# A fused attention and ternary-FFN layer: weights as 8-bit integers read as floats, stored in pairs by SyncE; the fill plan of slots 17 to 48 laid out anew

### Which function is being tuned?

```python
scores = 30 * tanh((q @ k.T / 8) / 30)          # mask: j <= i and j > i - 1024
x = layernorm(x + softmax(scores) @ v @ Wo.T)
def quantize(W):
    gamma = mean(abs(W))
    return clip(round(W / (gamma + 1e-5)), -1, 1)
h = relu(x @ quantize(W1).T + b1)               # W1: 4096 x 1024
x = layernorm(x + h @ quantize(W2).T + b2)      # W2: 1024 x 4096
```

### Which lines change?

- GpSimd's last step of the quantization writes +64, 0 or -64 as 8-bit integers, whose bits read as FP8 are +2, 0 and -2, instead of bf16 +1, 0, -1. To make up for the two factors of 2, norm1 multiplies by 0.25 and b1 by 0.5.
- The 64 stores that GpSimd issued, which cast bf16 to FP8 on the way, become 32 stores of two passes each, issued by SyncE without a cast.
- Wo, which eight GpSimd DMAs cast from DRAM to DRAM, is now staged: SyncE loads it, GpSimd casts it, SyncE stores it.
- The plan: eight q items move from slots 28 to 31 to slots 19 to 22; Wo of block 0 takes slots 24 to 27, two to a slot; st1 of block 0 moves from slot 29 to 28; the second threshold moves from slot 40 to 42; the later feed-forward runs begin at slots 66 and 88 instead of 67 and 89. The aux work is packed anew.

```diff
@@ -112,9 +113,9 @@
 
-THR1_AT, THR2_AT = 18, 40
+THR1_AT, THR2_AT = 18, 42
 COST = {"gamma": 1.25, "cast1": 0.5, "center": 0.8, "rstd1": 3.4, "norm1": 0.8, "scale1": 0.8}
-ROOM = (2.6, 3.8, 1.3)
+ROOM = (2.0, 2.0, 0.4)
 EARLY = [("norm1", k, dc) for k in range(1, NBLK) for dc in range(DCH)]
@@ -129,20 +130,18 @@
     held = q_items(4, 1) + q_items(5, 1)
-    for n, slot in enumerate((25, 25, 25, 26, 26, 26, 27, 27)):
-        fill[slot].append(("wo", 0, n))
-    fill[28] += held[0:2]
-    fill[29] += held[2:4] + [("st1", 0, 0), ("st1", 0, 1)]
-    fill[30] += held[4:6]
-    fill[31] += held[6:8]
-    spread(fill, 32, 2, f1_items(0))
+    spread(fill, 24, 2.0, wo_items(0))
+    for n in range(4):
+        fill[19 + n] += held[2 * n:2 * n + 2]
+    fill[28] += [("st1", 0, 0), ("st1", 0, 1)]
+    spread(fill, 32, 2.0, f1_items(0))
     fill[THR2_AT].append(("gam", 1, 0))
...
     spread(fill, 48, 2.1, first, (58, 62))
-    spread(fill, 67, 3.3,
+    spread(fill, 66, 3.3,
            f1_items(1)[:6] + [("st2", 0, 0), ("st2", 0, 1)] + f1_items(1)[6:]
@@ -151,7 +150,7 @@
             + f2_items(3, 0, 8) + [("st2", 3, 0), ("st2", 3, 1)])
-    spread(fill, 89, 4, late)
+    spread(fill, 88, 4.0, late)
 
@@ -189,10 +188,10 @@
     aux[2] += [("gamma", 0, 0), ("gamma", 1, 0)]
-    pack(3, [("gamma", i, 0) for i in range(2, 32)])
+    pack(3, [("gamma", i, 0) for i in range(2, 32)], 2.0)
     aux[THR1_AT].append(("thr", 0, 0))
     for n, i in enumerate(range(32, NPASS)):
-        pack(THR1_AT + 1 + n * 2 // 3, [("gamma", i, 0)], 1.3)
+        aux[THR1_AT + 1 + int(n * 0.717)].append(("gamma", i, 0))
     assert all(("gamma", 31, 0) not in aux[c] for c in range(THR1_AT, NSLOT))
@@ -253,7 +252,7 @@
 
-QUANT_AT = [at + 1.5 + n * 0.63 for at in (THR1_AT, THR2_AT) for n in range(32)]
+QUANT_AT = [at + 1.0 + n * 0.68 for at in (THR1_AT, THR2_AT) for n in range(32)]
 
@@ -263,7 +262,7 @@
         loads.append((AUX_AT[("gamma", i - 4, 0)] + 0.6 if i >= 4 else -1, "gamma", i, 0))
-        loads.append((QUANT_AT[i - 3] if i >= 3 else 12 + i, "quant", i, 0))
+        loads.append((QUANT_AT[i - 3] if i >= 3 else 14 + i, "quant", i, 0))
     for (kind, k, t), m in TILES.items():
@@ -271,6 +270,7 @@
         loads.append((STAGE_KEY.get((kind, k), -2 + 0.01 * n) + 0.8 * h * ((kind, k) in STAGE_KEY), "stage", n + 3, 0))
+    loads += [(QUANT_AT[62] + 0.01, "store", 30, 0), (QUANT_AT[63] + 0.7, "store", 31, 0)]
     loads.append((AUX_AT[("gamma", NPASS - 1, 0)] + 1, "x", 1, 0))
@@ -278,12 +278,14 @@
          + [("x", 0, h) for h in range(4)] + [("wk", 1, 0)] + [("wq", 1, h) for h in range(4)]
-         + [("x", cb, h) for cb in (3, 4, 5) for h in range(4)])
+         + [("x", cb, h) for cb in (3, 4, 5) for h in range(4)] + [("wo", hc, 0) for hc in range(DCH)])
 NSTAGE = len(STAGE)
 STAGE_DONE = {(kind, k): max(n for n, t in enumerate(STAGE) if t[:2] == (kind, k)) + 1 for kind, k, _ in STAGE}
-STAGE_KEY = {("x", 3): 1.5, ("x", 4): 4.5, ("x", 5): 8.5}
-
-SEMS = ("consts", "xf0", "xf1", "xf2", "xf3", "wqc", "stg", "xcast", "q0", "q0a", "q0d", "lds", "vrl", "bl", "wos",
+STAGE_KEY = {("x", 3): -0.5, ("x", 4): 5.0, ("x", 5): 11.0}
+STAGE_KEY.update({("wo", hc): 13.6 + 0.01 * hc for hc in range(DCH)})
+WO_STAGE = NSTAGE - DCH
+
+SEMS = ("consts", "xf0", "xf1", "xf2", "xf3", "wqc", "stg", "xcast", "q0", "q0a", "q0d", "lds", "vrl", "bl", "bh",
         "qin0", "qin1", "qin2", "qin3", "q1red", "gpart", "thr", "vch",
@@ -347,7 +349,7 @@
         qld = [sb(f"qld{i}", [128, 1024], F32) for i in range(3)]
-        qout = [sb(f"qout{i}", [128, 1024], BF16) for i in range(NQO)]
+        qout = [sb(f"qout{i}", [128, 2048], I8) for i in range(NQO)]
 
@@ -391,14 +393,13 @@
                 if kind == "wo" and k == 0:
-                    sync.wait_ge(sem["wos"], 16 * DCH)
+                    sync.wait_ge(sem[f"qout{t % NQO}"], 16 * (t // NQO + 1))
                 if kind == "wo":
...
                     if k == 0:
-                        for n in (2 * item, 2 * item + 1):
-                            sync.wait_ge(sem[f"qout{n % NQO}"], 16 * (n // NQO + 1))
+                        sync.wait_ge(sem[f"qout{item % NQO}"], 16 * ((DCH + item) // NQO + 1))
                     dst, src = ring8[m % NRING][:, :], (w1q if kind == "f1" else w2q)[t]
@@ -425,12 +426,27 @@
                 sync.dma_start(qld[b][:, :], src).then_inc(sem[f"qld{b}"], 16)
+                if i < 3:
+                    wo_store(DCH - 3 + i)
+                elif i >= 4 and i % 2 == 0:
+                    quant_store(i // 2 - 2)
+
+            def wo_store(hc):
+                sync.wait_ge(sem["stg"], WO_STAGE + hc + 1)
+                sync.dma_start(wob[hc], qout[hc % NQO][:, :].bitcast(BF16)).then_inc(sem[f"qout{hc % NQO}"], 16)
+
+            def quant_store(j):
+                sync.wait_ge(sem["q2cmp"], 2 * j + 2)
+                sync.dma_start((w1q if j < 16 else w2q)[j % 16], qout[j % NQO][:, :].bitcast(FP8)
+                               ).then_inc(sem[f"qout{j % NQO}"], 16)
 
...
                     src = wkP[k]
+                elif kind == "wo":
+                    src = woP[k]
                 elif kind == "wv":
@@ -438,6 +454,8 @@
                 sync.dma_start(qld[n % 3][:, :], src).then_inc(sem[f"qld{n % 3}"], 16)
+                if n >= WO_STAGE + 3:
+                    wo_store(n - WO_STAGE - 3)
 
@@ -453,6 +471,8 @@
                     gamma_load(a)
+                elif kind == "store":
+                    quant_store(a)
                 elif kind == "quant":
@@ -485,6 +505,10 @@
                     dst = wv_bf[:, c]
+                elif kind == "wo":
+                    dst = qout[k % NQO][:, :].bitcast(BF16)
+                    if k >= NQO:
+                        gpsimd.wait_ge(sem[f"qout{k % NQO}"], 16 * (k // NQO))
                 else:
@@ -499,9 +523,6 @@
                 stage_cast(n)
-            for hc in range(DCH):
-                gpsimd.wait_ge(sem["q1red"], 25 + hc)
-                gpsimd.dma_start(wob[hc], woP[hc]).then_inc(sem["wos"], 16)
 
@@ -522,15 +543,11 @@
                 gpsimd.wait_ge(sem["qb"], i + 1)
-                if i >= NQO:
-                    gpsimd.wait_ge(sem[f"qout{i % NQO}"], 16 * (i // NQO))
-                gpsimd.tensor_scalar(qout[i % NQO][:, :], qld[(NSTAGE + i) % 3][:, :], -ROUND, 1.0, ALU.add, ALU.mult
+                j = i // 2
+                if i % 2 == 0:
+                    gpsimd.wait_ge(sem[f"qout{j % NQO}"], 16 * ((DCH + j) // NQO))
+                gpsimd.tensor_scalar(qout[j % NQO][:, (i % 2) * 1024:(i % 2 + 1) * 1024], qld[(NSTAGE + i) % 3][:, :], -ROUND, 64.0, ALU.add, ALU.mult
                                      ).then_inc(sem["q2cmp"], 1)
-
-            def quant_store(i):
-                gpsimd.wait_ge(sem["q2cmp"], i + 1)
-                dst = (w1q if i < 32 else w2q)[(i % 32) // 2][:, (i % 2) * 1024:(i % 2 + 1) * 1024]
-                gpsimd.dma_start(dst, qout[i % NQO][:, :]).then_inc(sem[f"qout{i % NQO}"], 16)
 
@@ -571,12 +588,9 @@
                     to_round(i)
-                    if i % 32:
-                        quant_store(i - 1)
                     if i % 32 < 31:
...
                     ternary(i)
-                quant_store(32 * w + 31)
             ln1_center(1)
@@ -828,7 +842,7 @@
                 n = GROUP[it][0]
-                scalar.wait_ge(sem["bl"], 16 * 2)
+                scalar.wait_ge(sem["bh"], 1)
                 scalar.wait_ge(sem["g"], n + 1)
@@ -961,8 +975,8 @@
                 vector.wait_ge(sem["xc"], DCH * k + dc + 1)
-                vector.tensor_tensor(QT_r[:, k, dc, :], xk[:, c], rstd1[:, :], ALU.mult
-                                     ).then_inc(sem["x2b"], 1)
+                vector.scalar_tensor_tensor(QT_r[:, k, dc, :], xk[:, c], 0.25, rstd1[:, :], ALU.mult, ALU.mult
+                                            ).then_inc(sem["x2b"], 1)
 
@@ -1014,7 +1028,6 @@
                 elif kind == "f1":
-                    vector.wait_ge(sem["bl"], 16 * 2)
                     vector.tensor_scalar(hT[:, j * 512:(j + 1) * 512], src[:, :],
@@ -1079,6 +1092,9 @@
                     evacuate(it)
+            vector.wait_ge(sem["bl"], 16 * 2)
+            vector.tensor_single_scalar(b1_sb[:, :], b1_sb[:, :], 0.5, ALU.mult).then_inc(sem["bh"], 1)
+            vector.wait_ge(sem["bh"], 1)
             for c in range(NSLOT):
```

More of the change, by code:

```diff
@@ L11 @@
 FP8 = mybir.dt.float8e4
+I8 = mybir.dt.int8
 AF = mybir.ActivationFunctionType
```

### What does the profiler show before the change?

The page is one execution under the profiler, slowest core; times in us unless marked ns, Lnnn a source line. Parts: engine busy times, 40 slices in busy tenths (PEclk is TensorE's granted clock), DMA queues, the critical chain, the costliest instruction groups (busy, mean ns, idle before and its releaser), DMA issues.

```text
span 1012.7 us, 18750 instructions; the slowest of 8 cores (998.5 to 1012.7 us)
## 1 busy us (share of the span) xinstructions
PE 881.0 (87%) x6692; PEld 374.9 (37%) x6692; DVE 516.1 (51%) x635; ACT 621.7 (61%) x489; POOL 434.0 (43%) x404
## 2 busy tenths in 40 slices
PE   3797977977597799998789998999999999999993
PEld 1343433323133344443233333334434444444441
DVE  1156865777975754555673322426624344642126
ACT  0399998966677699998777877768677110011000
POOL 2422114788937499999350160006206104517002
PEclk9899999989789899999899999999999999999997
DMA  8889699999438987886111133311211642224212
GB/s 225 223 256 317 226 263 213 283 266 284 114 114 260 331 220 197 237 228 164 33 42 43 45 133 131 89 43 51 65 53 54 219 123 64 84 62 145 85 42 84
DMA packets 58954, 154.69 MB, mean 153 GB/s; under 512 B 7024, under 2 KB 15472, under 8 KB 57968
## 3 DMA queue, kind: packets, MB, share of 16 engines
q1 hardware_dynamic: 48384, 135.65, 42.6%
q0 software_dynamic: 9904, 16.78, 8.4%
q10 hardware_dynamic: 576, 1.05, 0.3%
HBM read 138.78 MB, written 18.87 MB: 156 GB/s over the span
## 4 chain that ended last, share of the span: by engine, by line
PE 48%; ACT 19%; DVE 14%; issue 9%; DMA 8%; SPq 1%; POOL 1%; DVEq 0%; ACTq 0%; POOLq 0%
PE gps L714 17%; PE gps L700 14%; ACT Pst L868 10%; ACT Tst L850 7%; PE gps L668 4%; PE spsP L759 4%; PE pvO L789 4%; DVE QT L964 3%; PE gps L689 2%; DVE den_sb L894 2%; DMA qin<-w1P 2%; DVE var_sb L1043 2%; DMA qld<-wkP 2%; PE pvD L796 2%; DMA w1q<-qout 2%
## 5 line engine op out<-in xcount | busy, mean ns | idle before, releaser
L850 ACT ACTIVATE Tst<-spsP 128x1024 f32<-128x1024 f32 x288 | 278.4, 1023 | 84.5 <-PE spsP L759 64.2
L868 ACT ACTIVATE Pst<-Tst,cm 128x3072 bf16<-128x3072 f32 x96 | 274.0, 2854 | 12.6 <-ACT Tst L850 0.9
L700 PE MATMUL gps<-QT,ring 128*128 128x512 bf16 x1024 | 238.2, 388 | 19.7 <-DVE hT L1018 10.1
L714 PE MATMUL gps<-hT,ring 128*128 128x512 bf16 x1024 | 230.5, 382 | 6.3 <-DVE hT L1018 2.6
L759 PE MATMUL spsP<-QT,KT 64*64 64x512 bf16 x1152 | 112.2, 398 | 51.4 <-ACT Tst L850 44.9
L700 PEld LDWEIGHTS gps<-QT,ring 128*128 128x128 fp8e4 x1024 | 97.8, 99 | 153.7 <-issue 48.3
L714 PEld LDWEIGHTS gps<-hT,ring 128*128 128x128 fp8e4 x1024 | 97.5, 98 | 134.1 <-issue 23.6
L1018 DVE TENSOR_SCALAR hT<-gps,b_sb 128x512 bf16<-128x512 f32 x77 | 57.0, 748 | 156.3 <-PE gps L700 155.9
L833 ACT ACTIVATE hT<-gps,b_sb 128x512 bf16<-128x512 f32 x51 | 34.9, 685 | 119.8 <-PE gps L700 119.8
L789 PE MATMUL pvO<-Pst,Vv 128*32 128x512 bf16 x1152 | 104.1, 392 | 5.1 <-DVE QT L898 5.1
L513 POOL TENSOR_SCALAR qld<-qld,lim,nlim 128x1024 f32<-128x1024 f32 x64 | 80.2, 1254 | 38.0 <-DMA qld<-w1P 25.5
(11 more groups left out here) (81 smaller groups left out, 755.9 us busy)
## 6 DMA issues: line engine op xcount, KB each, us to landing
qin<-w1P SPq DMA_DIRECT2D x32, 512.0 KB, 7.1
qld<-w1P SPq DMA_DIRECT2D x32, 512.0 KB, 5.3
qin<-w2P SPq DMA_DIRECT2D x32, 512.0 KB, 7.5
ring<-w1q SPq DMA_DIRECT2D x64, 256.0 KB, 2.6
qld<-w2P SPq DMA_DIRECT2D x32, 512.0 KB, 4.8
ring<-w2q SPq DMA_DIRECT2D x64, 256.0 KB, 2.8
qld<-xP SPq DMA_DIRECT2D x20, 512.0 KB, 7.2
ring<-wob SPq DMA_DIRECT2D x32, 256.0 KB, 5.3
```

The lines of the kernel that those rows point to most:

```text
L700: mm = tensor.matmul(out[:, :], weight(tile, (fc % 2) * 8 + dc), QT_r[:, k, dc, :], start=(dc == 0), stop=(dc == DCH - 1))
L714: mm = tensor.matmul(out[:, :], weight(tile, fc % 16), hT[:, fc * 512:(fc + 1) * 512], start=(fc == 0), stop=(fc == NFC - 1))
L850: scalar.activation(Tst[:, (T % 3) * 1024:(T % 3 + 1) * 1024], spsP[T % 2][:, :], AF.Tanh, scale=1.0 / 240.0).then_inc(sem["tanh"], 1)
L868: scalar.activation(Pst[c % 2][:, :], Tst[:, :], AF.Exp, bias=cm30[:, :], scale=30.0).then_inc(sem["expd"], 1)
```

### How fast was the old version?

| what | value |
|---|---|
| time, median of 3 runs | 1014.65 us (1010.88 to 1103.46) |
| the profiled execution: its time, its span | 1014.21 us, 1012.7 us |
| spans of the eight cores | 998.5 to 1012.7 us |
| TensorE matmul busy | 881.0 us (87%) |
| ScalarE busy | 621.7 us (61%) |
| VectorE busy | 516.1 us (51%) |
| GpSimd busy | 434.0 us (43%) |
| moved by DMA | 154.69 MB, mean 153 GB/s |

### What happened to the run time?

The edit saved 4.0% of the run time.

The changed kernel takes 972.89 us (median of 4 runs, the fastest 970.80), the kernel before 1012.84 us in the same comparison: a ratio of 0.9597, 95% interval 0.9565 to 0.9629. In some executions the cores of one die ran at a lower clock and took longer (one in four of either kernel here): all ratios go by the other runs, and where a profile shows it, only the undisturbed die is read. The slowest core's span falls from 1012.7 to 971.6 us; the eight cores lie between 962.4 and 971.6 us.

A forecast was written before the change was run, and what follows sets the result against it. Between 200 and 350 us what feeds TensorE was taken as the bound, not its own work: a 49 us gap, half expected back. 1014.65 - 25 gives about 990 us, range 966 to 1015.

The forecast's parts named there:

- Faster, 990 us between 966 and 1015: Whole kernel: predicted 990 us, from 1014.65; chances 0.57 faster by over 2%, 0.32 within 2%, 0.11 slower by over 2%.
- the share of the gap that comes back: Between 200 and 350 us: of 49 us (TensorE's 36 us idle, some 13 from lower clock), half, 25 us, returns.
- the DMA time: Cast-free stores and Wo's staging: some 36 us of DMA time go, part of them where DMA is full.
- f1 starts 10 to 15 us sooner: Block 0: q items leave slots 28 to 31 and st1 comes a slot earlier, so f1 starts 10 to 15 us sooner.
- the normalization was late for the q items beside it: Block 0's normalization, 11.35 us of VectorE in the chain, ends late because eight q items stand beside it.
- GpSimd's long wait for W1: GpSimd waits 25.5 us for W1, once 15.7 while SyncE's list stands behind ring loads that f1 has not freed.
- GpSimd waits 17.0 us for its own stores: Second cause of the gap between 200 and 350 us: GpSimd's 17.0 us wait for its stores, on which the change acts.
- Wo's staging costs a few us: Staging adds eight casts to GpSimd and puts Wo's traffic beside the gamma loads: a few us.
- Later stages move up unchanged: Stages after the gap, near TensorE's bound, only start sooner, so 25 us come off 1014.65.
- The other side: SyncE's list also waits for pass pairs, delaying gamma loads and second threshold; no gap recovered: about 1030 us; slower chance 0.11.
- 4 us for each of four slots: On the slower side, overfull slots 19 to 22, which receive the q items, cost 4 us each.

### Why was the prediction right, and where it was wrong?

The main cause of the 40 us is the new plan, worth 18 us with the old stores, and on top of it the new data path, worth another 23, by the traces through GpSimd's faster quantization. With the plan alone the kernel took 995.6 us, with the data path alone (8-bit integers, stores in pairs by SyncE, Wo staged) 1010.9 us, with both 972.9.

The plan acts on the attention's chunks 28 to 42: they take 119 to 127 us before, 90 to 96 with the plan alone, 113 to 117 with the data path alone, and 90 or 91 with both. In the changed kernel f1 of block 0 starts 17 us sooner and the second threshold comes 21 us sooner (at 328.6 instead of 349.9 us on the slowest cores).

The stores cut a pass of the quantization from 3.9 to 3.3 us. With the plan alone W2 ends at 473.2 us, GpSimd centers block 1 only behind it, and chunks 57 to 69, which hold f2 of block 0 and the start of f1 of block 1, take 106 to 114 us; with both, W2 ends at 450.6 us and these chunks take 98 to 100. That the pace of GpSimd is what the stores give is read from the traces; no run took the 0.59 us of a store's issue away by itself.

That the data path alone gave only 3 us does not show that the stores need the plan. With the plan of before, Wo's staging stood ahead of W1's last loads in SyncE's list, and all cores lost time ahead of the first threshold (23 to 27 us between chunks 18 and 19 instead of 6 to 8). What the stores alone would give without that loss was not measured.

Point by point:

- *Faster, 990 us between 966 and 1015.* Measured 972.9: the side and the range held, the size was 40 us instead of 25. That it lies in the range is in part luck: two steps were wrong (the share of the gap that comes back, and the DMA time), and GpSimd's faster passes, by the traces the reason for some 23 us, were in none.
- *Of the gap of 49 us, half comes back, as slots 29 to 31 hold attention alone and leave TensorE partly idle.* This is the term that was mis-sized. In chunks 28 to 42 the attention now moves at nearly ScalarE's 6.0 us a chunk (three tanh and one exp), and an idle TensorE costs nothing there. The stretch shrank by some 33 us, to 6 or 7 us above ScalarE's pace.
- *f1 starts 10 to 15 us sooner since the q items leave and the sums for the norm come a slot earlier; the normalization was late for the q items beside it.* It started 17 us sooner (263.9 instead of 280.9), but moving the eight q items alone gave nothing: 1019.2 us, a ratio of 1.0043. What is left of the plan as a reason is that the sums for the norm and the normalization each stand a slot earlier, and that the normalization itself takes 4.9 to 5.8 us instead of 10.1 to 13.2, as GpSimd happens to wait for loads beside it; no run separates these two.
- *GpSimd's long wait for W1 comes from SyncE's list standing behind f1.* Right: SyncE stood there for 14.9 us on the slowest core before, and on no core after. But this was not all of the stall at the second threshold. The sums of W2's magnitudes, 12 of 32 in slots 36 to 39 before and none in slots 29 to 31, held the loads back as well. With these sums and the threshold put back in their old slots the kernel took 981.7 us. The prediction didn't name them, though the aux plan was in the diff.
- *GpSimd waits 17.0 us for its own stores, and the change ends that.* Right: in the changed kernel the quantization doesn't wait for them.
- *The stores free some 36 us of DMA time.* Wrong. The time of the sixteen engines fell from 516 to 507 us; with Wo's casting DMAs kept it was 495. The step took all of the 85 us of GpSimd's queue for the weights. Some 18 us of them are GpSimd's stores of the output (6.29 MB), which stay. Of the 67 us that left that queue, 57 came back on SyncE's. What the stores saved was time of GpSimd, 0.6 us in each of 64 passes, which the prediction left out of its sum.
- *Wo's staging costs a few us.* With Wo cast by GpSimd's DMAs again the kernel took 971.9 us: no cost, no gain with the new plan. With the plan of before its loads and stores were, by the trace, what cost some 19 us ahead of the first threshold.
- *Later stages move up unchanged.* Nearly so. Starting the later feed-forward runs a slot sooner moved work from behind the attention into it; with that put back the time was 973.8 us.
- *The other side: SyncE's list delays the gamma loads and the second threshold.* It did not happen in the changed kernel, where the second threshold came 21 us sooner on the slowest cores. With the plan of before the list did delay gamma loads, W1's last, though behind Wo's staging and not behind pairs of passes. The fuller slots did cost something: from chunk 19 to 24 the changed kernel takes 7 us longer on average (38.5 instead of 31.7), where the prediction had 4 us for each of four slots.

### What carries over to other kernels?

When a consumer is planned sooner, ask in the same step whether its producer can deliver sooner: here the plan was worth 18 us with the old producer and 40 with the faster one. When a new transfer enters a list that is worked off in order, look at what stands behind it: under the plan of before, Wo's staging held back three loads that a threshold needed, and a run meant to price the stores priced that as well. Where loads go through a few buffers, the place of the work that frees them is the pace of the loads, so spread that work evenly up to the point that needs it all. And find out which engine sets a stretch's pace before counting another engine's idle time there as loss.

### What did the runs show of the hardware?

VectorE can stand still for GpSimd longer than one GpSimd instruction. In the kernel before, the timeline of the two engines (start, us, instruction) shows a VectorE product with both inputs in SBUF, 128x512, at the moment at which GpSimd begins eight subtractions:

```profile
480.07 10.25 DVE L1043 TENSOR_TENSOR var_sb<-mean 128x512 f32<-128x512 f32 x1 [0.39 <-PE gps L689]
...
479.92 9.85 POOL L540 TENSOR_TENSOR x2b_t<-x2b_t,mean 128x512 f32<-128x512 f32 x8
```

It ends at 490.3, after all eight have run. (The cast of 4.43 us in the kernel with the plan alone began in the middle of such a run and ended with it as well.) In the changed kernel the same product came ahead of GpSimd's run:

```profile
446.80 1.38 DVE L1056 TENSOR_TENSOR var_sb<-mean 128x512 f32<-128x512 f32 x1 [1.74 <-PE gps L703]
```

1.38 us. In the kernel before, four of the eight cores show the product held for 9.4 to 10.3 us, and a fifth the step two behind it, for 9.8 us; on these five, chunk 62 takes 13.6 to 14.8 us. On the other three the product ran in the middle of GpSimd's run in 0.7 us, and chunk 62 takes 9.1 us, as on all cores after the change. So a change of order that nobody planned is worth some 5 us there on five cores. What decides whether VectorE gets in between is not shown.

The Trainium skill, page "SBUF — State Buffer", section "SBUF: two separate sides", says that the two engines share a pair of ports which one holds for a whole instruction while the other is blocked. The traces agree that VectorE was blocked and not slowed, as the product and the cast ended with GpSimd's run wherever in it they had begun; on five cores the block lasted through a run of eight instructions, on three it did not.

The normalization of block 0 shows the same two engines side by side. Its eight products of 128x512 took 10.1 to 13.2 us with GpSimd at work beside them (the kernel before), and 4.9 us with GpSimd standing still (the plan alone, on all cores, with the same instruction). The cause of this difference was not tested.
